# Powers of the first normalisations a step later on GpSimd, and another order of loads and first work in a cross-attention and expert kernel

**Profile.** One profiled execution on the slowest core, in us unless ns is written; L12 is line 12 of the kernel. 1 busy time (PEld: TensorE's weight loads), 2 busy tenths in 40 slices (PEclk: granted clock), 3 DMA queues, 4 the chain that ended last, 5 costly groups with the idle time before them and its releaser, 6 DMA issues.

```text
span 395.0 us, 8984 instructions
## 1 busy us (share of the span) xinstructions
PE 354.4 (90%) x3013; PEld 309.2 (78%) x3013; DVE 248.8 (63%) x933; ACT 194.0 (49%) x439; POOL 229.5 (58%) x195
## 2 busy tenths in 40 slices
PE   6879899886999998485999999999999999999980
PEld 2556677674787785374999999999999999999970
DVE  5678999796799996541445464555545555455440
ACT  3468778775588885221434443444434444344320
POOL 6372431547476777771166385763857648458674
PEclk9899999999699998668999999999999999999997
DMA  8998101221223222115034547345473453723332
GB/s 242 275 304 292 20 9 23 57 70 50 60 55 106 69 64 75 53 52 157 2 27 63 133 36 176 28 57 135 41 175 27 63 132 33 165 31 36 28 30 23
DMA packets 41158, 34.33 MB, mean 87 GB/s; under 512 B 8336, under 2 KB 37520, under 8 KB 40976
## 3 DMA queue, kind: packets, MB, share of 16 engines
q1 hardware_dynamic: 26592, 23.40, 20.6%
q0 software_dynamic: 13568, 9.58, 17.8%
q10 hardware_dynamic: 960, 0.87, 0.7%
HBM read 21.12 MB, written 17.73 MB: 98 GB/s over the span
## 4 chain that ended last, share of the span: by engine, by line
PE 65%; DVE 11%; POOL 9%; issue 6%; ACT 4%; DMA 3%; POOLq 1%; SPq 0%; DVEq 0%; ACTq 0%
PE bank L917 18%; PE bank L673 11%; PE bank L675 9%; PE bank L674 9%; POOL slots L440 6%; PE bank L776 4%; DVE mneg L1023 3%; PE bank L744 2%; PE bank L767 2%; PE bank L908 2%; PE bank L793 1%; DMA maskr<-in_mask 1%; POOL rstd L415 1%; DVE rall L1073 1%; PE bank L727 1%
## 5 line engine op out<-in xcount | busy, mean ns | idle before, releaser
L472 POOL DMA_INDIRECT out<-ys,idx x80 | 125.3, 1566 | 84.5 <-DVE ys L1304 38.4
L1331 DVE TENSOR_TENSOR h<-sg,bank 128x256 f32<-128x256 f32 x160 | 66.1, 418 | 87.8 <-ACT sg L658 79.5
L658 ACT ACTIVATE sg<-bank 128x256 f32<-128x256 f32 x160 | 61.6, 385 | 108.6 <-PE bank L675 107.6
L673 PE MATMUL bank<-ex_hi,w_hi 128*128 128x256 f32 x320 | 96.2, 301 | 1.0
L674 PE MATMUL bank<-ex_hi,w_lo 128*128 128x256 f32 x320 | 89.9, 281 | 0.0
L675 PE MATMUL bank<-ex_lo,w_hi 128*128 128x256 f32 x320 | 89.8, 281 | 0.0
L917 PE MATMUL bank<-w_raw,h 128*128 128x128 f32 x640 | 78.0, 275 | 0.8 <-DVE h L1331 0.8
L917 PEld LDWEIGHTS bank<-w_raw,h 128*128 128x128 f32 x640 | 74.8, 192 | 1.0 <-DVE h L1331 1.0
L440 POOL DMA_INDIRECT slots<-rall,slot x64 | 63.0, 984 | 18.2 <-issue 17.7
L673 PEld LDWEIGHTS bank<-ex_hi,w_hi 128*128 128x128 f32 x320 | 60.9, 190 | 4.1 <-issue 2.5
L675 PEld LDWEIGHTS bank<-ex_lo,w_hi 128*128 128x128 f32 x320 | 61.1, 191 | 0.0
(11 more groups left out here) (122 smaller groups left out, 543.8 us busy)
## 6 DMA issues: line engine op xcount, KB each, us to landing
slots<-in_empty SPq DMA_DIRECT2D x8, 660.0 KB, 10.3
xl<-slots SPq DMA_DIRECT2D x7, 660.0 KB, 6.8
w_raw<-in_wgu SPq DMA_DIRECT2D x8, 512.0 KB, 3.5
w_raw<-in_wdn SPq DMA_DIRECT2D x8, 256.0 KB, 4.0
out<-X SPq DMA_DIRECT2D x16, 128.0 KB
X<-in_x SPq DMA_DIRECT2D x3, 512.0 KB, 7.4
out<-ys,idx POOLq DMA_INDIRECT x80, 3.3
slots<-rall,slot POOLq DMA_INDIRECT x64
```

What stands on the lines that cost most here:

```text
L472: nc.gpsimd.indirect_dma_start(out=out[:, :], out_offset=bass.IndirectOffsetOnAxis(ap=IDX[v][:, j:j + 1], axis=0), in_=YS[c][:, t, :], in_ ...
L658: nc.scalar.activation(SG[m % 2][:], GATE_PS[m % 2][:, 0:2 * P], ACT.Silu).then_inc(sg_ready, 1)
L673: nc.tensor.matmul(ps, hi, m_hi, start=True, stop=False)
L1331: nc.vector.tensor_tensor(H[n % 2][:, f, :], SG[m % 2][:], UP_PS[m % 2][:, 0:2 * P], ALU.mult).then_inc(h_ready, 1)
```

**Timings so far.**

| what | value |
|---|---|
| median of 3 runs | 396.43 us (394.82 to 400.27) |
| profiled execution: time, span | 396.81 us, 395.0 us |
| mean granted clock of TensorE | 0.954 of full |
| TensorE matmul busy | 354.4 us (90%) |
| VectorE busy | 248.8 us (63%) |
| ScalarE busy | 194.0 us (49%) |
| GpSimd busy | 229.5 us (58%) |

**Reference program.**

```python
# x (16, 256, 128), ctx (16, 64, 128), mask (16, 64); 16 heads of 8; 8 experts, top 2, capacity 640, hidden 512
def xattn(H, T, mask, Wq, Wk, Wv, Wo):          # H = layernorm(x)
    q = shape(H @ Wq) * 8 ** -0.5
    k, v = shape(T @ Wk), shape(T @ Wv)
    scores = einsum('bhqd,bhkd->bhqk', q, k) + (1 - mask)[:, None, None, :] * finfo.min
    return merge(softmax(scores) @ v) @ Wo

def moe(x):                                      # x = layernorm(x1)
    probs, idx = top_k(softmax(x @ gate_w.T), 2)
    probs = probs / sum(probs)
    # each (token, k) gets a rank in its expert in token order; ranks over 640 are dropped
    disp[e, rank] = x
    expert_out = einsum(silu(disp @ wi_gate) * (disp @ wi_up), wo)
    return sum over k of weight_k * expert_out[e, rank]

x1 = x + xattn(layernorm(x), ctx, mask, ...)
out = x1 + moe(layernorm(x1))
```

**Change tried.** GpSimd takes the power for four tiles in the step after the one at whose end VectorE makes their variance, from step 3 on; in steps 0 and 1 it stays where it was. The constants leave ScalarE's queue for SyncE's, behind the first half of the context and the first tiles of X and ahead of the row mask; the value weights go the other way. The four small transfers of the `ext` row into the keys are issued ahead of the three large loads of X. The projection of the values waits for its own weights only, and the output weights and gate are waited for where they are first used. TensorE forms the first query before the values of the first batches, ScalarE follows, and the second half of the context is masked and split earlier on VectorE and ScalarE.

```diff
@@ sync
             sp.dma_start(X[:, 0:4, :], x_t[:, 0:4, :]).then_inc(x_in[0], 16)
+            sp.dma_start(C[:], const).then_inc(const_in, 16)
             sp.dma_start(MASKR[:], mask).then_inc(maskr_in, 16)
             sp.dma_start(CTX[:, 8:16, :], ctx[:, 8:16, :]).then_inc(ctx_in[1], 16)
-            sp.dma_start(WV[:], wv).then_inc(w_in, 16)
             sp.dma_start(X[:, 4:8, :], x_t[:, 4:8, :]).then_inc(x_in[1], 16)
+
+            sp.wait_ge(ext_step, 2)
+            sp.wait_ge(kc_set, 2)
+            for g in range(GROUPS):
+                sp.dma_start(KC[ONE_ROW:ONE_ROW + 1, :, g, :], EXT[:]).then_inc(ext_in, 16)
             for q in range(1, 4):
                 sp.dma_start(X[:, 8 * q:8 * q + 8, :], x_t[:, 8 * q:8 * q + 8, :]).then_inc(x_in[q + 1], 16)
             sp.dma_start(WO[:], wo).then_inc(w_in, 16)
             sp.dma_start(GATE[:], gate).then_inc(w_in, 16)
-
-            sp.wait_ge(ext_step, 2)
-            sp.wait_ge(kc_set, 2)
-            for g in range(GROUPS):
-                sp.dma_start(KC[ONE_ROW:ONE_ROW + 1, :, g, :], EXT[:]).then_inc(ext_in, 16)
@@ gpsimd, step(i)
                 if there(i - 2):
                     inverse_deviation2(i - 2)
-                if i in MOMENTS:
+                if i < 2:
                     inverse_deviation(MOMENTS[i])
+                elif i > 2 and i - 1 in MOMENTS:
+                    inverse_deviation(MOMENTS[i - 1])
@@ scalar
             act.dma_start(WK[:], wk).then_inc(wk_in, 16)
-            act.dma_start(C[:], const).then_inc(const_in, 16)
             act.dma_start(WQ[:], wq).then_inc(wq_in, 16)
+            act.dma_start(WV[:], wv).then_inc(wv_in, 16)
...
             keep_turned(0)
+            queries_hi(0)
             keep_values(0)
-            queries_hi(0)
             stack_queries(0, 0)
+            context_hi(1)
             stack_queries(0, 1)
             keep_values(1)
-            context_hi(1)
@@ tensor
             def project_values(n):
-                pe.wait_ge(w_in, 48)
+                pe.wait_ge(wv_in, 16)
...
             def output(b):
...
+                pe.wait_ge(w_in, 32)
...
             turn(0)
+            pe.wait_ge(wq_in, 16)
+            queries(0)
             pe.wait_ge(any_ready, 1)
             project_values(0)
-            pe.wait_ge(wq_in, 16)
-            queries(0)
             project_values(1)
@@ vector
             queries_lo(0)
+            mask_context(1)
             moments(1)
-            mask_context(1)
+            context_lo(1)
             row_max(0, 0)
-            context_lo(1)
```

More of the change, by code:

```diff
@@ L213, in program @@
         ext_in, wk_in, wq_in, sel_ready = sem("ext_in"), sem("wk_in"), sem("wq_in"), sem("sel_ready")
+        wv_in = sem("wv_in")
         filled = sem("filled")
```

**Predicted.** The prediction took the expert part, from about 185 us, as bound by TensorE and untouched, with the gain in the attention pipeline: 5.2 + 2.0 + 1.0 = 8.2 us, so 396.4 to 388.2 us; nearer 391 or, if slower, 398 us.

**Effect.** The kernel now needs 2.9% less time.

| | before | after |
|---|---|---|
| median | 396.28 us (394.82 to 400.27, 4 runs) | 385.17 us (385.02 to 386.74, 4 runs) |
| profiled execution: time, span | 396.81, 395.0 us | 385.02, 383.2 us |
| mean granted clock of TensorE | 0.954 | 0.963 |

The ratio is 0.9707 with a 95% interval of 0.9644 to 0.9769: 2.9% faster, 11.1 us between the medians. The forecast was 388.2 us, 8.2 us less. The direction and the main mechanism were right; the gain is larger by a third, two terms were mis-sized, and about 2 us of it stay without a cause. (In the runs beside the experiments the kernel before took between 394 and 404 us, and a ratio leaves out executions over 1.5% above the fastest, so it is not the quotient of the medians.)

The account below looks back on a forecast made before the run.

Parts of the forecast that it names:

- the main mechanism: Attention pipeline: with GpSimd's power a step later, its sends start about 4 us earlier and nearly all VectorE waits go, 5.2 us.
- The stall of VectorE: Attention steps: VectorE stands still 5.6 us in three waits for GpSimd's late second power; 5.2 us of it would go.
- The clock: Around 95 us: a lower granted clock follows the long stall, and a smaller hole may avoid part; 1.0 us, a guess.
- The opening: Start of the kernel: query first, in TensorE's 1.09 us wait before the values' projection; 2.0 us for the opening as a whole.
- the query's selection: Opening: with the query formed first, its selection starts about 0.9 us earlier.
- the second scores: Opening: the second scores, at 20.81 us before the change, start about 1.3 us earlier.
- the second half of the keys: Opening: at 22.82 us after 1.51 us of idle time, it can start up to 2.8 us earlier.
- The feared slowdown: Opening: late row mask holds VectorE before the context's first split, X loads come late, TensorE's clock falls; ends at 398 us.
- The prediction's branch towards 391 us: Attention steps behind: if GpSimd's sends bound them, part of the gain is handed back and the result is nearer 391.

**Why the prediction was right in its mechanism and too small in its size.**

The main cause of the measured 11.1 us is that GpSimd no longer waits 3.9 us in steps 5 and 7 for variances that nobody needs yet. With that edit alone the kernel took 389.4 us (ratio 0.985, 0.977 to 0.993), and 7.0 us of the gain lie between steps 0 and 9 of its trace. With the opening alone it took 394.5 us (ratio 0.996, 0.992 to 1.000). What failed in the prediction are sizes: the clock's term, put at 1.0 us, measured 3.1 us, and the opening's, put at 2.0 us, kept 1.1 us, since the edit of the powers makes a collision that the prediction left out. Some 2 us of the gain have no shown cause. The gain from the powers has two halves: VectorE's stall, and the clock that TensorE lost behind it.

- **The stall of VectorE, forecast 5.2 us: right.** The prediction said that the sends would start about 4 us earlier and that VectorE's waits for the second power would go. The first send of step 5 came 1.2 us behind the power and not 5.9, so 4.7 us earlier against it, and the waits fell from 5.6 to 0.2 us. Steps 7 and 9 became 2.0 us and 6.2 us shorter, of which 3.1 us in step 9 are the clock, so the stall itself is 2.0 + 3.1 = 5.1 us.

- **The clock, forecast as a guess of 1.0 us: the term that was mis-sized most.** It is worth 3.1 us. In the kernel before TensorE stood still for 2.86 us until 98.63 us, and from about 99 to 106 us its granted clock was 0.50, the lower of its two levels (1.2 GHz); nearly all matmuls of step 9 behind the hole ran at that. With dummy matmuls in that hole and all waits of VectorE kept, step 9 took 10.43 us and not 13.51. The time didn't fall with it (395.2 us, ratio 0.996): in that execution the clock fell behind the 1.82 us hole of step 7, ahead of the dummy matmuls, for the same 3.08 us. With both holes filled the clock stayed full from 78 to 110 us and the kernel took 393.2 us, a ratio of 0.992 (0.987 to 0.996) to the kernel before. The Trainium skill, "TensorE: Matmul & The Clock Gate", section "Part 1: The HAM clock gate", says that the array's clock is gated to half according to how busy it has been recently; by that rule a change that shortens a hole can win more than the hole, and the trace agrees (13.51 against 10.43 us for the same work). It could have been sized from the trace of before alone: the matmuls of step 9 against the same ones in the steps behind it, which took 7.2 to 7.4 us where step 9 took 13.5, of which the hole of 2.9 us explains less than half.

- **The opening, forecast 2.0 us: right to start with, then half lost.** The first query in TensorE's wait and the earlier split of the context gave 2.46 us by the end of step 0, and the same opening alone gave 2.57. Of its parts, the query's selection came 0.85 us earlier (0.9 was forecast), the second scores 0.82 us (1.3) and the second half of the keys 2.49 us (up to 2.8). What the prediction missed is a collision that the powers' edit makes in step 2: GpSimd's last spreading of the keys had been held behind the late power, and now starts at once, at 42.36 us, just ahead of VectorE's second normalisation at 42.69 us. That took 1.91 us and not 0.60, and step 3's lead fell by 1.32 us to 1.14. With the powers' edit alone step 3 was longer by as much (9.34 us for 8.03). With just that one power put back the normalisation took 0.59 us and the step 8.03 us and not 9.35; the kernel took 384.3 us for 385.2, a difference within the noise. The Trainium skill, "SBUF — State Buffer", section "SBUF: two separate sides", says that GpSimd and some forms of VectorE's instructions share a pair of ports, and that whoever starts first has them for a whole instruction; the trace agrees, as the first of the two operations of the normalisation took 1.65 us, until 44.34 us, just behind the end of the spreading at 44.26 us, and the second ended at 44.60 us. The collision is shown by the run with the power put back; that it is on these ports is not shown by any run.

- **Sum.** 2.46 - 1.32 + 2.03 + 0.15 + 6.17 = 9.5 us are there by step 9, and all but the 0.15 is explained above. Another 1.3 us appear at the end of the attention part, and 1.0 us in the expert part, which the change doesn't touch. The end of the attention part took 34.3 us before and 33.0 after, but between 32.4 and 34.4 us over the five experiments, with no order by what they changed, so these 2.3 us are not put down to the change; what sets them stays open. Against the forecast of 8.2 us, the 11.8 us between the two spans are 3.6 us more: 2.1 from the clock, 0.9 less from the opening, 0.1 less from the stall, 0.2 in small differences and these 2.3.

- **The feared slowdown did not come.** The row mask behind the constants was read at 7.82 us and not at 8.00, and the first split of the context was at 8.40 us and not at 8.58. The context itself came in 0.83 us earlier (5.98 for 6.81 us), and the wait for the mask (0.68 us of idle VectorE; 0.64 to 0.68 in all three traces with the new order, none in the four with the old) ate all but 0.18 us of that. So the cost that the prediction feared is there, but what came earlier covered it. The loads of X, issued 6.6 us later (11.05 for 4.43 us), were waited for by nobody.

- **The sends as the next limit.** The prediction's branch towards 391 us, that the sends hand part of it back, fell: the lead of 9.48 us at step 9 is still 9.51 us at step 15.

**What to carry to other kernels.**

An engine that runs its queue in order passes the latest of its inputs on to all that stands behind it. Look for an operation whose result is needed steps later and whose input comes last, and move it behind the urgent work. When a stall is sized, compare also the matmuls behind the hole with the same ones of a later step: what the clock costs there comes on top. And when an operation is no longer held back, look at what it will now run beside: here its own lateness had kept GpSimd's long multiply out of VectorE's way.

**What the runs showed of the hardware that was not expected.**

- The clock fell behind one hole of TensorE or behind the other, not by the size of the hole: the kernel before, with 1.81 us in step 7 and 2.86 us in step 9, lost it in step 9; the same kernel with the later hole filled lost it behind 1.82 us, with nothing changed up to there. Each fall cost the same 3.08 us.
- It may fall in the opening as well. In three other kernels with the old opening (the powers' edit alone, and the two with dummy matmuls) it was 0.83 in the mean of 20 to 30 us, behind a hole of TensorE of 1.51 us, and their step 0 ended 1.2 to 1.6 us later than that of the profiled kernel before (29.29, 29.36 and 29.62 us for 28.07), which had the same hole and kept full clock there. The three traces with the new opening, in which TensorE is busy 9.07 to 9.29 us of these ten, have full clock there. So the opening may be worth a little more in the mean than the 2.5 us of the two traces compared. That was seen, and not tested.
- The opening varies for one more reason. The first twelve matmuls of the keys, from about 9 us on, take 0.39 or 0.63 us each (the first 0.47 or 0.74), and how many take the longer time differs between the traces: none with the powers' edit alone, seven in the changed kernel, all twelve with one power put back. There step 0 ended 1.1 us later than in the changed kernel, 0.8 us of it from this. In that trace the profile gives the granted clock as 1.00 over the whole of these matmuls, so the row of the clock alone does not show this.
- A GpSimd multiply of 113 x 1024 elements stretched two VectorE operations of 128 x 128 from 0.60 to 1.91 us in both traces in which it started just ahead of them (the changed kernel, and the one with the powers alone). The other traces have 0.59 or 0.60 us there. The kernel before shows the same once in its opening: two such operations of VectorE at 23.29 us took 1.73 us beside a spreading that had started at 22.77 us and ended at 24.67. So does the changed one, with 2.08 us at 24.69 us beside a spreading from 24.53 to 26.43 us.
